# Final layer and item scores in passes of 64 users, placed inside the halves of later lanes

## What was changed

The end and the scores go by single passes of 64 users (four ends instead of two). A step is now a window of 2,000 items for 64 users (13 for each pass, the last of 1,000): four products of 64 x 64 by 64 x 500, one for each half of the table's partitions and each half of the result's, into a pair of banks; two evictions of 128 x 500; two stores of 64 rows by 1,000 items. Six or seven steps stand in each half from `end=0` on, one at each named point (`a` to `j`) of the half; 39 of the 52 steps stand in halves and 13 in the tail, where ScalarE and VectorE evict one bank of the pair each. The norm of an end (`b`), its feed-forward and its `z` stand in the `done` half of its pass, the final norm (`c`) and `hid` in the next half. Bank pairs in use are one up to step 18, two up to step 25, then three. The end's tiles move to the memory of the first tokens, its products from bank `pm` to `pr`, and its last normalization is one instruction with subtract and multiply.

```diff
-        EARLY = 2 * 19
+        TURN_TWO, TURN_THREE = ITEMS + 6, 2 * ITEMS
...
+        def window(k):
+            c, at = k // ITEMS, k % ITEMS * WINDOW
+            return c, at, min(WINDOW, NO - at) // 4
+        def multiply(pe, items):
+            for k in items:
+                c, at, w = window(k)
                 b, use = home[k]
...
                 if use > 1:
                     pe.wait_ge(left[b], use - 1)
-                at = slice(half * D, half * D + D)
-                nc.tensor.matmul(banks[b][:, 0:NSL], hid[at, c * P:(c + 1) * P], embT[at, j * NSL:(j + 1) * NSL],
-                                 start=True, stop=True).then_inc(product, 1)
+                    pe.wait_ge(left[b + 1], use - 1)
+                for half in range(2):
+                    for odd in range(2):
+                        h = slice(odd * D, odd * D + D)
+                        m = nc.tensor.matmul(banks[b + odd][half * BATCH:half * BATCH + BATCH, 0:w], hid[h, c * BATCH:(c + 1) * BATCH],
+                                             embT[h, at // 2 + half * w:at // 2 + half * w + w], start=True, stop=True, skip_group_check=True)
+                        if half == 1:
+                            m.then_inc(product, 1)
+        def leave(engine, items, odds=range(2)):
+            for k in items:
...
+                if k >= SBUFS:
+                    engine.wait_ge(stored[k % SBUFS], 32 * (k // SBUFS))
+                for odd in odds:
+                    engine.wait_ge(product, 2 * k + odd + 1)
+                    to = outs[k % SBUFS][:, 0:2 * w].rearrange("p (n h) -> p n h", h=2)[:, :, odd]
+                    if engine is nc.scalar:
+                        m = nc.scalar.activation(to, banks[b + odd][:, 0:w], ACT.Copy)
+                    else:
+                        m = nc.vector.tensor_copy(to, banks[b + odd][:, 0:w])
+                    m.then_inc(left[b + odd], 1)
...
-        TAIL = range(SLICES, GROUPS * SLICES)
-        EVEN, ODD = TAIL[0::2], TAIL[1::2]
+        TAIL = range(LAST * ITEMS, STORES)
...
             for n in range(1, LAST - 1):
                 half(engine, first=(0, n + 1), second=(1, n), zero=(1, n + 1), done=n - 1)
-                half(engine, first=(1, n + 1), second=(0, n + 1), zero=(0, n + 2), rows=n)
-            half(engine, first=(0, LAST), second=(1, LAST - 1), zero=(1, LAST), done=LAST - 2)
-            half(engine, first=(1, LAST), second=(0, LAST), rows=LAST - 1)
-            half(engine, second=(1, LAST), done=LAST - 1, end=0, slices=cut(("rest", 16), at=0))
-            half(engine, rows=LAST, slices=cut(("q", 0), ("s2", 3), ("flag", 3), ("p2T", 4), ("rest", 2), at=16))
-            half(engine, done=LAST, slices=cut(("a2", 2), ("o2", 8), at=28))
-            half(engine, end=1, slices=cut(("h", 1), ("o", 1), ("z", 1), ("fin", 5), ("rest", 4), at=38))
+                half(engine, first=(1, n + 1), second=(0, n + 1), zero=(0, n + 2), rows=n, end=n - 1, slices=spread("bcdegi", 0))
+            half(engine, first=(0, LAST), second=(1, LAST - 1), zero=(1, LAST), done=LAST - 2, slices=spread("abcdehj", 6))
+            half(engine, first=(1, LAST), second=(0, LAST), rows=LAST - 1, end=LAST - 2, slices=spread("bcdegi", ITEMS))
+            half(engine, second=(1, LAST), done=LAST - 1, slices=spread("abcdehj", ITEMS + 6))
+            half(engine, rows=LAST, end=LAST - 1, slices=spread("bdfghi", 2 * ITEMS))
+            half(engine, done=LAST, slices=spread("abcdefj", 2 * ITEMS + 6))
+            half(engine, end=LAST)
...
+                    for half in range(2):
+                        sp.dma_start(out[c * BATCH:(c + 1) * BATCH, at + 2 * w * half:at + 2 * w * (half + 1)],
+                                     outs[k % SBUFS][half * BATCH:half * BATCH + BATCH, 0:2 * w]).then_inc(stored[k % SBUFS], 16)
```

More of the change, by code:

```diff
@@ L47, in recommender @@
     NSL = 500
-    SLICES = NO // NSL
-    STORES = GROUPS * SLICES // 2
+    WINDOW = 4 * NSL
+    ITEMS = -(-NO // WINDOW)
+    STORES = PASSES * ITEMS
     SBUFS = 7
-    PG = P // BATCH
     SEQS = LANES * PASSES
@@ L60, in recommender @@
     ROUNDS = [(k, e) for k in range(RAW_LOADS) for e in range(2) if e == 0 or (k + 1) * CHUNK <= NO]
-    assert HALF % NSL == 0 and (NO % CHUNK) % (2 * EL) == 0 and (NO % CHUNK) // (2 * EL) <= P
+    assert NO % WINDOW in (0, WINDOW // 2) and (NO % CHUNK) % (2 * EL) == 0 and (NO % CHUNK) // (2 * EL) <= P
     ctx = ExitStack()
@@ L131, in recommender @@
         bvb = S2[:, 5, 3 * P:3 * P + 3 * D // 2].bitcast(BF16).rearrange("p (k f) -> p k f", f=D)
[L132 to L138, removed]
+        ends = tokens[:, 0:3].rearrange("p n t f -> p (n t f)")
+        cenE, zmE = ends[:, 0:D], ends[:, D:2 * D]
+        hatE = ends[:, P:2 * P]
+        finE = ends[:, 2 * P:3 * P]
+        yTE, hTE, zE = (ends[0:D, i * P:(i + 1) * P] for i in (3, 4, 5))
+        ebn = sb("ebn", [P, 6])
+        es = {k: sb("es_" + k, [P, 1]) for k in ("sum", "diff", "m2", "rho", "tmp", "rstd")}
         bn = sb("bn", [P, LANES, 2, TILES, 6])
@@ L228, in recommender @@
         LAST = PASSES - 1
-        EARLY = 2 * 19
+        TURN_TWO, TURN_THREE = ITEMS + 6, 2 * ITEMS
         home, used = [], [0] * len(banks)
[L231 to L234, removed]
+        for item in range(STORES):
+            pair = 0 if item < TURN_TWO else item % 2 if item < TURN_THREE else item % 3
+            used[2 * pair] += 1
+            used[2 * pair + 1] += 1
+            home.append((2 * pair, used[2 * pair]))
+        first_two = next(i for i in range(STORES) if home[i][0] == 2)
+        first_three = next(i for i in range(STORES) if home[i][0] == 4)
         ids_tiles = ids.rearrange("b s -> (b s)").rearrange("(q r p) -> r q p", r=TR, p=P)
@@ L433, in end_pe @@
                 pe.wait_ge(dve_end, DE.at(c, "hatb"))
-                m = nc.tensor.transpose(pm[:, 0:GP], cenE.rearrange("p t f -> p (t f)"), ident[:])
+                m = nc.tensor.transpose(pr[0:D, 0:P], cenE, ident[:])
             elif step == "h":
                 pe.wait_ge(act_end, AE.at(c, "yT"))
-                m = nc.tensor.matmul(pm[:, 0:GP], bd["w1b"][:], yTE, start=True, stop=True)
+                m = nc.tensor.matmul(pr[0:D, 0:P], bd["w1b"][0:D, 0:D], yTE, start=True, stop=True)
             elif step == "o":
                 pe.wait_ge(act_end, AE.at(c, "hT"))
-                m = nc.tensor.matmul(pm[:, 0:GP], bd["w2b"][:], hTE, start=True, stop=True)
+                m = nc.tensor.matmul(pr[0:D, 0:P], bd["w2b"][0:D, 0:D], hTE, start=True, stop=True)
             elif step == "z":
                 pe.wait_ge(dve_end, DE.at(c, "z"))
-                m = nc.tensor.transpose(pm[:, 0:GP], zE, ident[:])
+                m = nc.tensor.transpose(pr[:, 0:D], zE, ident[0:D, 0:D])
             else:
                 pe.wait_ge(dve_end, DE.at(c, "hatc"))
-                for i in range(PG):
-                    m = nc.tensor.transpose(pm[:, i * P:(i + 1) * P], hatE[:, i, :], ident[:])
+                m = nc.tensor.transpose(pr[:, 0:P], hatE, ident[:])
             m.then_inc(pe_end, 1)
@@ L451, in end_act @@
             if step == "yT":
-                m = nc.scalar.activation(yTE, pm[:, 0:GP], ACT.Identity, scale=col[:, 9:10], bias=col[:, 10:11])
+                m = nc.scalar.activation(yTE, pr[0:D, 0:P], ACT.Identity, scale=col[0:D, 9:10], bias=col[0:D, 10:11])
             elif step == "hT":
-                m = nc.scalar.activation(hTE, pm[:, 0:GP], ACT.Relu, bias=col[:, 7:8])
+                m = nc.scalar.activation(hTE, pr[0:D, 0:P], ACT.Relu, bias=col[0:D, 7:8])
             else:
-                m = nc.scalar.activation(finE, pm[:, 0:PG * P], ACT.Identity, scale=col[:, 12:13], bias=col[:, 13:14])
+                m = nc.scalar.activation(finE, pr[:, 0:P], ACT.Identity, scale=col[:, 12:13], bias=col[:, 13:14])
@@ L457, in end_act @@
             m.then_inc(act_end, 1)
         def end_norm(dve, c, k, rows_in):
-            for t in range(PG):
-                m = nc.vector.bn_stats(bn[:, 0, 0, t, :], rows_in[:, t, :])
-            m.then_inc(dve_end, 1)
+            nc.vector.bn_stats(ebn[:], rows_in).then_inc(dve_end, 1)
             dve.wait_ge(dve_end, DE.at(c, "bn" + k))
             for name in CHAIN:
-                norm_step(dve, name, {q: sz[q][:, 0, 0, 0:PG] for q in sz}, lambda i: bn[:, 0, 0, 0:PG, i],
+                norm_step(dve, name, {q: es[q][:] for q in es}, lambda i: ebn[:, i:i + 1],
@@ L476, in end_dve @@
         def end_dve(dve, c, step):
             if step == "b":
[L478 to L481, removed]
+                dve.wait_ge(dve_row, DR.at(c, "x2"))
+                end_norm(dve, c, "b", X2[:, c, :])
             elif step == "z":
                 dve.wait_ge(pe_end, PE.at(c, "o"))
-                nc.vector.scalar_tensor_tensor(out=zE, in0=pm[:, 0:GP], scalar=col[:, 11:12], in1=yTE,
+                nc.vector.scalar_tensor_tensor(out=zE, in0=pr[0:D, 0:P], scalar=col[0:D, 11:12], in1=yTE,
@@ L493, in end_dve @@
```

(109 more changed lines are left out.)

28 lines of the change are left out of this document (11 added, 17 removed).

## The program it belongs to

```python
seq = (item_emb[input_ids] + pos_emb[None]) * mask          # 2048 users x 64 positions x 64
for i in range(2):
    x = _layernorm(seq, ln1_g[i], ln1_b[i])
    q = x
    x = _mha(q, seq, Wq[i], bq[i], Wk[i], bk[i], Wv[i], bv[i]) + q   # one head, causal, key and query masks
    x = _layernorm(x, ln2_g[i], ln2_b[i])
    x = jax.nn.relu(x @ W1[i] + b1[i]) @ W2[i] + b2[i] + x
    seq = x * mask
seq_emb = _layernorm(seq, lnf_g, lnf_b)[:, -1, :]
return seq_emb @ out_item_emb.T                              # 2048 x 25000, float32
```

## The kernel as it stood

| | |
|---|---|
| time, median of 3 runs | 444.76 us (443.72 to 462.64) |
| profiled execution | 441.46 us; its slowest core's span 439.7 us (all cores 437.7 to 439.7) |
| busy share | PE 66%, DVE 58%, POOL 52%, PEld 43%, ACT 38% |
| chain that ended last | POOL 46%, PE 21%, DVE 14%, issue 8%, DMA 6% |
| HBM | 12.42 MB read, 25.60 MB written, 86 GB/s over the span |
| output stores | 50 of 500 KB, median 5.9 us from issue to landing |

### One profiled run, no edit

One profiled execution on the slowest core, in us unless ns is written; L12 is line 12 of the kernel. 1 busy time (PEld: TensorE's weight loads), 2 busy tenths in 40 slices (PEclk: granted clock), 3 DMA queues, 4 the chain that ended last, 5 costly groups with the idle time before them and its releaser, 6 DMA issues.

```text
span 439.7 us, 6413 instructions; the slowest of 8 cores (437.7 to 439.7 us)
## 1 busy us (share of the span) xinstructions
PE 291.9 (66%) x2174; PEld 190.2 (43%) x2174; DVE 256.6 (58%) x971; ACT 166.0 (38%) x296; POOL 229.4 (52%) x414
## 2 busy tenths in 40 slices
PE   0014293070698787697976797979974868899770
PEld 0013272060476465464844556748553432534210
DVE  7451510660577586769795789697888331345440
ACT  1003131051146346237435235347441545377340
POOL 4888888888888888888888884000000000000000
PEclk9998686566599899699999699999997987899995
DMA  4126103010011000000000000000000093479998
GB/s 142 23 83 218 52 5 100 4 35 24 5 54 51 6 16 4 6 6 5 5 5 4 7 4 4 2 0 1 1 2 0 29 344 150 179 298 360 349 350 275
DMA packets 16374, 35.26 MB, mean 80 GB/s; under 512 B 6448, under 2 KB 8225, under 8 KB 16214
## 3 DMA queue, kind: packets, MB, share of 16 engines
q1 hardware_dynamic: 10176, 26.32, 16.7%
q10 hardware_dynamic: 2070, 7.52, 5.4%
q0 software_dynamic: 4096, 1.03, 1.5%
HBM read 12.42 MB, written 25.60 MB: 86 GB/s over the span
## 4 chain that ended last, share of the span: by engine, by line
POOL 46%; PE 21%; DVE 14%; issue 8%; DMA 6%; SPq 2%; ACT 1%; POOLq 0%; DVEq 0%; ACTq 0%
POOL s_tokens L1080 28%; POOL s_tokens L1088 9%; POOL s_tokens L1090 9%; DMA out_scores<-s_outs 4%; PE pl L513 4%; PE po L513 3%; PE pl L429 3%; SPq L1067 2%; DMA s_fill_row<-in_item_emb 2%; PE pl L608 1%; PE pl L572 1%; PE pr L561 1%; PE pl L617 1%; PE pm L625 1%; DVE s_work L858 1%
## 5 line engine op out<-in xcount | busy, mean ns | idle before, releaser
L1080 POOL DMA_INDIRECT s_tokens<-in_item_emb,s_idx_all x128 | 135.6, 1059 | 25.3 <-DVE s_tokens L358 5.2
L839 DVE BATCH_NORM_STATS2 s_bn<-s_tokens 128x6 f32<-128x64 f32 x128 | 17.5, 210 | 72.0 <-POOL s_tokens L1090 72.0
L429 PE MATMUL pl<-s_ident,s_work 128*128 128x128 f32 x192 | 29.8, 298 | 35.1 <-DVE s_work L891 23.3
L1090 POOL TENSOR_TENSOR s_tokens<-s_tokens,s_kept_all 128x64 f32<-128x64 f32 x128 | 43.1, 336 | 10.0
L1088 POOL TENSOR_TENSOR s_tokens<-s_tokens,s_pos 128x64 f32<-128x64 f32 x128 | 45.6, 357 | 3.4
L513 PE MATMUL pl<-s_embT,s_hid 64*128 64x500 f32 x120 | 40.0, 629 | 2.8 <-ACT s_outs L524 2.8
L429 PEld LDWEIGHTS pl<-s_ident,s_work 128*128 128x128 f32 x192 | 22.8, 151 | 41.4 <-DVE s_work L891 24.6
L524 ACT ACTIVATE s_outs<-pl 128x500 f32<-128x500 f32 x43 | 25.6, 634 | 21.3 <-DMA out_scores<-s_outs 9.6
L513 PE MATMUL po<-s_embT,s_hid 64*128 64x500 f32 x80 | 28.8, 670 | 1.5 <-ACT s_outs L524 1.5
L748 ACT ACTIVATE s_work<-pl,s_col 128x512 f32<-128x512 f32 x16 | 11.7, 775 | 36.1 <-PE pl L429 36.0
L733 ACT ACTIVATE s_work<-pl,s_cbias 128x512 f32<-128x512 f32 x16 | 11.0, 688 | 37.4 <-PE pl L608 37.4
(11 more groups left out here) (219 smaller groups left out, 613.6 us busy)
## 6 DMA issues: line engine op xcount, KB each, us to landing
out_scores<-s_outs SPq DMA_DIRECT2D x50, 500.0 KB, 5.9
s_outs<-in_out_emb ACTq DMA_DIRECT2D x12, 512.0 KB, 4.4
s_tokens<-in_item_emb,s_idx_all POOLq DMA_INDIRECT x128, 2.4
s_S<-in_const ACTq DMA_DIRECT2D x1, 1025.0 KB, 8.0
s_work<-in_ids SPq DMA_DIRECT2D x16, 4.0 KB
s_last_i<-in_ids SPq DMA_DIRECT2D x8, 0.1 KB
s_outs<-in_out_emb ACTq DMA_DIRECT2D x1, 106.0 KB
s_S<-in_rows SPq DMA_DIRECT2D x1, 96.0 KB
```

The lines of the kernel that those rows point to most:

```text
L429: m = nc.tensor.transpose(bank[:, x * P:(x + 1) * P], flat(tile, x * P, (x + 1) * P), ident[:])
L839: m = nc.vector.bn_stats(bn[:, u, 1, t, :], SEQ(n0, u)[:, t, :])
L1080: nc.gpsimd.indirect_dma_start(out=tokens[:, q, t, :], out_offset=None, in_=item_emb, in_offset=bass.IndirectOffsetOnAxis(ap=idx_all[:, i: ...
L1090: nc.gpsimd.tensor_tensor(here, here, bc(kept_all[:, j * PER:(j + 1) * PER]), ALU.mult).then_inc(seq_made, 1)
```

## Timing with the edit

Run time went up by 3.3%.

The changed kernel took 459.27 us (median of 4 runs) where the kernel before took 444.24 us: ratio 1.0331, 95% interval 1.0292 to 1.0370. It is slower by 15 us; forecast were 425 us. One run of each kernel was in a slower state of the chip (470.91 and 462.64 us) and is left out of the ratio. The profiled execution had a span of 456.1 us on its slowest core, 453.0 us in the mean of the eight (before 438.5).

A forecast was written before the change was run, and what follows sets the result against it. It took the last 115 us as two latency-bound halves, then store-bound. hid at 395.4 + 8 - 4 - 2 = 397, span end near 420 after a 22 us tail, plus 5 to measured time: 425 us, range 414 to 441.

The forecast's parts named there:

- Thirteen steps go into halves still paced by GpSimd's gathers.: Earlier halves of the attention: 13 of the steps go where GpSimd's gathers were said to set the pace; no separate size.
- 8 us of delay up to 324, and minus 4 to 356.: Halves to 324 us: 8 us delay; 324 to 356: closing block and half an end chain lost, seven steps added, minus 4.
- The sum: Time of the last hid: 395.4 + 8 - 4 - 2 = 397 us, the minus 2 for the final end's interleaved products.
- One end normalization costs VectorE 3 us.: Normalization of an end in the earlier halves: 3 us of small steps on VectorE (324.12 to 327.20).
- 18.3 us of stores and 4 us of latency after the last end.: Tail after hid: 6.4 MB at 349 GB/s plus latency, 22 us where 44.3 stood; the main gain, 22 us.
- The strongest way to the other side: Halves to 356 us: 20 steps each put 2 us on the chain, 40 us, about 457 us; slower by over 2%: 0.06.

## Afterwards

### Why the prediction was wrong

The forecast was 425 us, faster; measured were 459.3 us against 444.2 us before. Of the 34 us between forecast and measurement 26 lie ahead of the last end (397 us forecast, 423.1 measured) and 8 in the stretch behind it (22 against 29.9).

**Main cause.** The ends and the score steps (2,000 items for 64 users each) were put between other work on queues that run in order, in halves that could not hide them, and fell on the chain there. The last lane group's attention products started 31.9 us later (326.8 to 358.7 us, means of the eight cores), and the last end 28.0 us later (395.1 to 423.1 us), while the stretch behind it became only 13.5 us shorter (43.4 to 29.9). With the 26 score steps of the first two passes left out the attention products started at 338.9 us; with the first three ends left out, at 347.5. The ends alone thus delay by 12.1 us and the steps alone by 20.7, together the whole within 1 us (one run each). TensorE's granted clock does not explain it: from 212 us to those products it was 0.93 to 0.97 before and 0.92 to 0.95 after, by estimate 2 us of its 125 us of work.

**"Thirteen steps go into halves still paced by GpSimd's gathers."** This step failed first: it let 13 of the steps cost nothing. From 212 us on VectorE waited for gathered tokens once, for 3.0 to 5.0 us depending on the core, and near 242 us the chain of the kernel before left GpSimd; the steps begin at 246 us or later. GpSimd was busy to 268 us and most of the earlier chain was its, but it was no longer what those halves waited for. A busy engine was taken for a pacing one; the waits of that stretch would have told.

**"8 us of delay up to 324, and minus 4 to 356."** The prediction charged 8 us for the six steps of the half before the last group's attention products and for the norms. The delay at those products was 31.9 us. The price of a step came out right: about 1 us of TensorE was read from the old products (the row of 1.04 us is two of them in four instructions, not four, and a step's eight instructions take as long), and the 20 steps ahead of that point cost 1.0 us each. With their evictions and stores removed and the products kept, those products started at 352.4 us: TensorE's share is 13.5 us, 0.7 us a step, and that of the evictions, the waits for them and the stores 6.3 us. The sum failed, because it hid most of the steps behind slack that was not there: TensorE was busy 44 of the 50 us from 250 before. From the attention products to the next half nothing was won either: 28.9 us before, 28.6 after on core 0, as six steps and the end of another pass stood there in place of the closing block of 16 products and the old end. Up to the last end 3.9 us of the delay came back (31.9 to 28.0), where the sum had 6.

**"One end normalization costs VectorE 3 us."** The price was right, but it falls on TensorE too. The norm is a chain of some 16 dependent small operations on VectorE, and the transpose that needs it stands ahead of the attention products on TensorE, which waited 3.4 us for it (243.4 to 246.8 in the first such half). From 226 to 362 us TensorE's waits for both kinds of norm came to 9.4 to 10.9 us on the eight cores, close to the 12.1 us that the ends were found to cost. That the waits are all of it was not tested: behind the first one TensorE's granted clock was 0.58 for 4 us, mostly the lower level of 1.2 GHz, and the 32 attention products took 3.10 us, where the kernel before had 2.15.

**"18.3 us of stores and 4 us of latency after the last end."** Measured were 29.9 us. Of the 7.6 us missing, 5.1 belong to the cut stores: with one store of 128 rows for each step, at aligned addresses, the stretch took 24.8 us and the kernel 453.5 us. The other 2.5 us are the start, 6.5 us beside the 18.3 where 4 were allowed: in the first 10 us after the last end the DMA engines were busy 0.51 on core 0 (0.56 on core 6 with whole stores). TensorE held them up there: behind its waits in the last end the granted clock was 0.50, the level of 1.2 GHz, for 5 us, in which TensorE was busy 4.95 us for three steps; at 1.00 a step took 0.84. In the kernel before, with products between the steps of its last end, the clock was 1.00 from 385 to 395 us and 0.95 to 1.00 to 405. That taking those products out cost the clock is read from these rows and was not tested by itself. The prediction took the rate of 349 GB/s from stores of 128 rows and gave no price to cutting them. Put alone into the kernel before, cutting cost 15.8 us (458.3 us). The Trainium skill, page "DMA: Bandwidth & Descriptors", section "Rules for kernel authors", advises against two transfers to disjoint partition halves and for one over 128 partitions; the traces agree, with 274 GB/s for the cut stores against 350.

**What was right.** The stores did move forward, and the last portion was halved. The strongest way to the other side named the cause, steps whose products and evictions land on the chain, and its time of 457 us was near. But that was luck, since errors cancelled: it had 2 us for each of 20 steps and no price for the ends, with a tail of 22 us, where 1.0 us a step, 12 us of ends and a tail of 30 us were measured.

### What to carry to other kernels

Before work is moved into a stretch to overlap, read from the waits of that stretch which engine has idle time there, and charge the full price of each piece to every in-order queue it stands in: a dependent chain on one engine is a stop on the next engine if its consumer stands ahead of that engine's main work. That an engine is busy to the end of a stretch doesn't say that the others wait for it. When a transfer changes shape, take its rate from transfers of that shape, and price it by where transfers are waited for: the same cut cost 16 us in one kernel and about 5 in the other.

### What the runs showed of the hardware

- Stores of 250 KB went out on one queue at one in 0.94 us (35 in 32.8 us) with the engines busy 0.83 and 271 GB/s; stores of 500 KB reached 1.03 and 350. With every second one issued by GpSimd the rate was 314 GB/s at 0.97. The same section of the Trainium skill's page "DMA: Bandwidth & Descriptors" says that spreading over issuers brings no bandwidth and saves only issue time; here the second issuer brought back 9 of the 16 us that cutting the stores had cost.
- Rows of 4,000 bytes that start 16 bytes past a multiple of 32 were written at 238 to 270 GB/s on the eight cores with the DMA engines busy 1.03 to 1.05 (435 to 440 us), the same rows from a multiple of 32 at 346 to 366 GB/s and 1.01 to 1.03. Only the start of the rows, but for the last store of a pass, differs between the two kernels. No other starts were tried, so which multiple decides is not shown.
- Products of 64 x 64 by 500 columns cost what those of 64 x 128 cost for as many scores: four fill a step's 64 x 2,000 scores in 0.84 us at best in the tail (432.23 to 433.07), as two of the old ones did for 128 x 1,000 (396.40 to 397.24), both at a granted clock of 1.00. The cut into quarters itself was free.
- In the changed kernel's last end TensorE was busy 1.50 of 4.60 us at a granted clock of 0.50 (1.2 GHz; core 0, 422.4 to 427 us). The steps behind it started at 0.50 too, three of them in 5.0 us (427.06 to 432.06), and went on at 1.00 (2.4 GHz) with 0.84 us a step.
